# Where ScalarE builds the matrices of a path, and who adds the last early unit

### What does this kernel compute?

```python
D = _pairwise_euclidean(small, large)
R = _dtw_cost(D)      # r = d[i,j] + min(up, left, diag)
i_idx, j_idx, valid = _backtrack(R, T_small, T_large)
expanded = zeros((T_large, d)).at[j_idx].add(small[i_idx] * valid)
...
x = x + alignment(ctx_1024, layernorm(x))
# feed-forward part on y = layernorm(x), y_prev = y one token before
xr = mu_r * y + (1 - mu_r) * y_prev
xk = mu_k * y + (1 - mu_k) * y_prev
out = sigmoid(xr @ W_r) * (square(relu(xk @ W_k)) @ W_v)
x = x + out
```

### What was edited?

- Start: `first_deviation(g + 2)` (the sd of level g + 2) runs ahead of `column_terms` and `level_out`.
- Early units: while TensorE sums a block, ScalarE builds the first half of the next unit's `pm`; only the second half is interleaved with the copies of tiles.
- The last early unit (11) is no longer copied by ScalarE and added by a transfer; VectorE adds its tiles to `acc` from PSUM after the last backward step. `mid_norm(0)` waits for 11 accumulating transfers, not 12.
- The last count loads go out two from SyncE's and two from ScalarE's queue.
- The first late matrix is built in halves of 512 columns instead of 256 and 768, and the second part stands after `mid_norm(1)` instead of before `token_shift(0, 0)`. 5 filler matmuls of 10 are left ahead of it.

```diff
@@ -57,7 +57,7 @@
 EARLY = len(UNITS) - B
 STAGE_BLOCK = [P * c // TB for c in STAGES]
 
-UNITS_AT = {STAGE_BLOCK[u // B] - 1 - u % B: [u] for u in range(EARLY)}
+UNIT_AT = {STAGE_BLOCK[u // B] - 1 - u % B: u for u in range(EARLY)}
 BUILD_AFTER = {0: 1, 2: 2, 6: 3}
 EBANK = (2, 3, 6, 7)
 
@@ -311,6 +311,11 @@
             o = 2 * B * (n - 1) + B * h + b
             return d_written[o % 4], 16 * (o // 4 + 1)
 
+        def skewed(stage, b):
+
+            return bass.AP(cnt_scr.tensor, SEG * b * NT + SKEW * (SEG - 1) + P * STAGES[stage] + 1,
+                           [[NT - SKEW, SEG], [P * NT - 1, 2], [1, P * UC]])
+
         LATE = P + SKEW * SEG // 2
 
         def rows_needed(k):
@@ -431,10 +436,8 @@
                     sp.wait_ge(cnt_written[0], 16 * ((i + 1) // 2))
                     if stage:
                         sp.wait_ge(path_in_psum, stage)
-                    for b in range(B):
-                        src = bass.AP(cnt_scr.tensor, SEG * b * NT + SKEW * (SEG - 1) + P * STAGES[stage] + 1,
-                                      [[NT - SKEW, SEG], [P * NT - 1, 2], [1, P * UC]])
-                        sp.dma_start(cun[SEG * b:SEG * b + SEG], src).then_inc(cun_loaded, 16)
+                    for b in range(B if stage < len(STAGES) - 1 else B // 2):
+                        sp.dma_start(cun[SEG * b:SEG * b + SEG], skewed(stage, b)).then_inc(cun_loaded, 16)
             for g in range(FG):
                 sp.wait_ge(y_ready, FT * (g + 1))
                 sp.dma_start(out_h[g], acc[:, FT * g:FT * g + FT]).then_inc(y_written, 16)
@@ -534,7 +537,7 @@
             pool.wait_ge(choice_mapped, NBLK - 2)
             load_parts(0)
             load_parts(1)
-            for u in range(EARLY):
+            for u in range(EARLY - 1):
                 if u >= 1:
                     load_parts(u + 1)
                 tile = JT * UNITS[u][1]
@@ -544,11 +547,9 @@
                     pool.wait_ge(early_taken, JT * u + 4 * h + 4)
                     if u:
                         pool.wait_ge(early_added[h], 16 * u)
-                    if u == EARLY - 1:
-
-                        pool.wait_ge(cun_loaded, 16 * B * len(STAGES))
                     pool.dma_start(acc[:, tile + 4 * h:tile + 4 * h + 4], estage[h],
                                    accum_op=ALU.add).then_inc(early_added[h], 16)
+            load_parts(EARLY)
             load_parts(EARLY + 1)
 
             def low_mix(g, m, dst):
@@ -666,11 +667,11 @@
             take_rows(0)
             row_squares(0)
             for g in range(1, JT):
+                if g + 2 < JT:
+                    first_deviation(g + 2)
                 column_terms(g - 1)
                 if g >= 2:
                     level_out(g - 2)
-                if g + 2 < JT:
-                    first_deviation(g + 2)
                 take_level(g)
             column_terms(JT - 1)
             level_out(JT - 2)
@@ -753,6 +754,14 @@
                 if i >= 2:
                     act.wait_ge(cnt_in_psum, i - 1)
                 act.activation(hist[:, k % 2, 0:n], ring_bytes[:, at:at + n, 1:W + 1], ACT.Copy).then_inc(hist_ready, 1)
+                u = UNIT_AT.get(k)
+                more = u is not None and u % B < B - 1
+                if more:
+
+                    if u:
+                        act.wait_ge(early_in_psum, JT * u)
+                    for step in range(3):
+                        path_part(u + 1, 0, step)
                 act.wait_ge(cnt_in_psum, i + 1)
                 if i:
                     act.wait_ge(cnt_rounded, i)
@@ -764,13 +773,11 @@
                 act.wait_ge(cnt_taken, i + 1)
                 act.activation(cnt[:, k % 2, :, 0:n], cmid[:, :, 0:n], ACT.Identity, bias=magic[:, 1:2])\
                     .then_inc(cnt_rounded, 1)
-                for u in UNITS_AT.get(k, ()):
-                    if u % B < B - 1 and u:
-                        act.wait_ge(early_in_psum, JT * u)
+                if u is not None and u < EARLY - 1:
                     for m in range(JT):
                         take_early(u, m)
-                        if u % B < B - 1 and m < 3 * UC:
-                            path_part(u + 1, m // 3, m % 3)
+                        if more and m < 3 * (UC - 1):
+                            path_part(u + 1, 1 + m // 3, m % 3)
                 if k in STAGE_BLOCK[:-1]:
                     stage = STAGE_BLOCK.index(k)
                     act.wait_ge(path_in_psum, 1 + stage)
@@ -780,6 +787,13 @@
                         act.wait_ge(early_in_psum, JT * (B * stage - 1))
                     for step in range(3 * UC):
                         path_part(B * stage, step // 3, step % 3)
+
+
+            for a in range(2):
+                act.wait_ge(cnt_written[a], 16 * (NBLK // 2))
+            act.wait_ge(path_in_psum, len(STAGES) - 1)
+            for b in range(B // 2, B):
+                act.dma_start(cun[SEG * b:SEG * b + SEG], skewed(len(STAGES) - 1, b)).then_inc(cun_loaded, 16)
 
             def deviation(g):
                 act.wait_ge(stats2_ready, g + 1)
@@ -995,12 +1009,12 @@
                     last = pe.matmul(sums, identb[:, :], hist[:, k % 2, 0:n, j].unsqueeze(2).broadcast_to([P, n, 2]),
                                      start=False, stop=(j == W - 1))
                 last.then_inc(cnt_in_psum, 1)
-                for u in UNITS_AT.get(k, ()):
-                    early_expand(u)
+                if k in UNIT_AT:
+                    early_expand(UNIT_AT[k])
                 if k in STAGE_BLOCK[:-1]:
                     row_counts(STAGE_BLOCK.index(k))
             row_counts(len(STAGES) - 1)
-            busy(10, 5)
+            busy(5, 5)
 
             def expand(g):
                 b = g // GB
@@ -1012,7 +1026,7 @@
                     j = P * (n % JT)
                     for i in range(UC):
 
-                        pe.wait_ge(late_pm_ready, UC * (b + (n >= FT)) + i + 1)
+                        pe.wait_ge(late_pm_ready, UC * (b + (n >= 2 * FT)) + i + 1)
                         for h in range(2):
                             last = pe.matmul(ps[n % 2][:, :], pm[u % 2][:, i, j:j + P], parts[u % 2][:, i, h],
                                              start=(i == 0 and h == 0), stop=(i == UC - 1 and h == 1))
@@ -1199,6 +1213,13 @@
             dve.sem_clear(dve_step)
 
             steps[0] = 0
+
+            u = EARLY - 1
+            for m in range(JT):
+                n = JT * UNITS[u][1] + m
+                dve.wait_ge(early_added[m // 4], 16 * (EARLY - B))
+                dve.wait_ge(early_in_psum, JT * u + m + 1)
+                dve.tensor_tensor(acc[:, n], acc[:, n], ps[EBANK[m % 4]][:, :], ALU.add).then_inc(early_taken, 1)
             dve.wait_ge(path_in_psum, len(STAGES))
 
             dve.wait_ge(pm_ready, UC * EARLY)
@@ -1225,7 +1246,9 @@
             def mid(g):
                 if g % GB == 0:
                     for h in range(2):
-                        dve.wait_ge(early_added[h], 16 * (EARLY - B + g // GB + 1))
+                        dve.wait_ge(early_added[h], 16 * min(EARLY - B + g // GB + 1, EARLY - 1))
+                    if g // GB == B - 1:
+                        dve.wait_ge(early_taken, JT * EARLY)
                 for n in range(FT * g, FT * g + FT):
                     dve.wait_ge(exp_in_psum, n + 1)
                     dve.tensor_tensor(acc[:, n], acc[:, n], ps[n % 2][:, :], ALU.add)\
@@ -1236,7 +1259,7 @@
             def mid_norm(g):
                 if g == 0:
                     for h in range(2):
-                        dve.wait_ge(early_added[h], 16 * EARLY)
+                        dve.wait_ge(early_added[h], 16 * (EARLY - 1))
                 if g:
 
                     dve.wait_ge(t2_in_psum, FT * g)
@@ -1273,16 +1296,16 @@
                 dve.wait_ge(rv_ready, n + 1)
                 dve.tensor_tensor(acc[:, n], acc[:, n], sig[n % 2], ALU.add).then_inc(y_ready, 1)
 
-            build(0, 0, FW)
+            build(0, 0, 2 * FW)
             mid(0)
             mid_norm(0)
             border(0)
-            build(0, FW, N)
             token_shift(0, 0)
             token_shift(0, 1)
             border(1)
             mid(1)
             mid_norm(1)
+            build(0, 2 * FW, N)
             for g in range(FG):
                 if g + 1 < FG:
                     token_shift(g + 1, 0)
```

### Where does the old version spend its time?

How to read it: one execution, slowest core, us unless ns; L and a number is a source line. 1 busy time by engine, 2 the same in 40 slices (tenths; PEclk the granted TensorE clock), 3 DMA queues, 4 the chain that set the end, 5 groups by cost and what they waited for, 6 DMA issues and landing times.

```text
span 1408.8 us, 20495 instructions
## 1 busy us (share of the span) xinstructions
PE 903.0 (64%) x4228; PEld 641.9 (46%) x4230; DVE 1262.0 (90%) x9585; ACT 598.0 (42%) x899; POOL 189.2 (13%) x224
## 2 busy tenths in 40 slices
PE   6979998827634433331021354565567999999998
PEld 4844433403211112320010243554454888888886
DVE  7899999999999999999999999999963888686673
ACT  4645554324223332121011177475672565565553
POOL 6200000000000000000000001011011344344432
PEclk9999999968866676566555567687678999999999
DMA  8458664545468887545210147679476010010000
GB/s 319 64 114 161 111 141 85 126 68 126 77 138 237 218 228 183 78 101 202 76 35 20 41 105 176 173 175 215 115 174 147 16 49 28 31 60 31 31 28 34
DMA packets 199102, 159.62 MB, mean 113 GB/s; under 512 B 149152, under 2 KB 154272, under 8 KB 195904
## 3 DMA queue, kind: packets, MB, share of 16 engines
q1 hardware_dynamic: 171728, 73.61, 24.9%
q0 software_dynamic: 8048, 42.49, 13.0%
q10 hardware_dynamic: 19200, 42.21, 8.9%
HBM read 80.84 MB, written 52.28 MB: 94 GB/s over the span
## 4 chain that ended last, share of the span: by engine, by line
DVE 65%; PE 24%; ACT 4%; DMA 3%; issue 2%; POOL 2%; SPq 0%; POOLq 0%; ACTq 0%; DVEq 0%
DVE rrow L1154 19%; PE ps L1035 17%; DVE reg_b L1191 12%; DVE rrow L1150 11%; DVE reg_b L1195 8%; DVE reg_b L1158 5%; DVE reg_b L1162 5%; DVE mrow L1147 4%; PE ps L1017 2%; PE ps L995 1%; PE ps L887 1%; DMA reg_a<-reg_b 1%; DMA count_scratch<-cnt 1%; PE ps L1027 1%; DMA reg_b<-count_scratch 1%
## 5 line engine op out<-in xcount | busy, mean ns | idle before, releaser
L1191 DVE TENSOR_TENSOR_SCAN reg_b<-reg_b 128x33 fp8e4<-128x33 bf16 x1120 | 324.5, 290 | 1.9
L1154 DVE TENSOR_TENSOR_SCAN rrow<-mrow,rrow,reg_b 128x33 f32<-128x33 f32 x1120 | 319.8, 286 | 0.0
L899 PE MATMUL ps<-reg_a,reg_b 128*128 128x512 f32 x448 | 214.4, 623 | 18.6 <-ACT reg_b L639 17.8
L1147 DVE TENSOR_TENSOR mrow<-rrow 128x32 f32<-128x32 f32 x1120 | 215.6, 193 | 1.0 <-DVE reg_b L1162 0.3
L1195 DVE STREAM_SHUFFLE reg_b<-reg_b 128x1 bf16<-128x1 bf16 x1120 | 169.3, 151 | 0.0
L1150 DVE STREAM_SHUFFLE rrow<-rrow 128x1 f32<-128x1 f32 x1120 | 169.0, 151 | 0.0
L993 PE MATMUL ps<-reg_b,identb 128*128 128x128 f16 (+1 forms) x18 | 5.1, 283 | 230.6 <-ACT reg_b L755 230.6
L899 PEld LDWEIGHTS ps<-reg_a,reg_b 128*128 128x128 f32 x448 | 83.8, 197 | 115.0 <-issue 96.4
L652 ACT ACTIVATE reg_b<-reg_b,magic 128x2048 bf16<-128x2048 f16 (+1 forms) x18 | 35.2, 1957 | 225.7 <-DVEq L1146 211.2
L1158 DVE TENSOR_TENSOR reg_b<-rrow 128x64 fp8e5<-128x64 f32 x560 | 113.0, 202 | 0.0
L1162 DVE TENSOR_TENSOR reg_b<-mrow,rrow 128x64 fp8e5<-128x64 f32 x560 | 112.9, 202 | 0.0
(11 more groups left out here) (158 smaller groups left out, 2175.2 us busy)
## 6 DMA issues: line engine op xcount, KB each, us to landing
reg_b<-in_ctx SPq DMA_DIRECT2D x16, 1024.0 KB, 8.8
d_scratch<-reg_b ACTq DMA_DIRECT2D x64, 256.0 KB, 4.7
part_scratch<-halves ACTq DMA_DIRECT2D x32, 512.0 KB, 5.8
slot<-part_scratch POOLq DMA_DIRECT2D x16, 1024.0 KB, 11.5
reg_b<-d_scratch SPq DMA_DIRECT2D x56, 256.0 KB, 7.4
reg_a<-etmp POOLq DMA_DIRECT2D x12, 1024.0 KB, 7.5
reg_a<-reg_b POOLq DMA_DIRECT2D x12, 1024.0 KB, 9.3
choice_scratch<-reg_b ACTq DMA_DIRECT2D x16, 528.0 KB, 5.6
```

The costliest lines, as they stand in the source:

```text
L899: pe.matmul(ps[q % 4][:, :], ctxT[n % 2][:, k, P * b:P * b + P], xnT[:, k, N * b + C * h:N * b + C * h + C], start=(k == 0), stop=False)
L1147: dve.tensor_tensor(mrow[:, r, 0:W], rrow[:, (r - 1) % RR, 1:W + 1], rrow[:, (r - 1) % RR, 0:W], ALU.min).then_inc(dve_step, 1)
L1154: dve.tensor_tensor_scan(rrow[:, r, 1:W + 2], mrow[:, r, :], dring[:, k % 2, t % TB, :], rrow[:, r, 0:1], ALU.min, ALU.add).then_inc(dve_s ...
L1191: dve.tensor_tensor_scan(ring_out[:, t % RING, 1:W + 2], choice[:, t % RING, :], ring[:, (t + 1) % RING, 1:W + 2], ring[:, (t + 1) % RING, ...
```

### What were the times without the change?

| | |
|---|---|
| median of 3 runs | 1412.04 us |
| the profiled execution | 1410.51 us, span 1408.8 us |
| busy share: PE, DVE, ACT, POOL | 64%, 90%, 42%, 13% |
| granted TensorE clock, mean | 0.802 of full speed |
| chain that ended last: DVE, PE, ACT, DMA | 65%, 24%, 4%, 3% |
| busy in 960 to 1045 us: PE, DVE, ACT | 47.69, 84.58, 48.96 us |
| busy in 1045 to 1084 us: PE, DVE, ACT | 25.80, 6.59, 15.21 us |
| busy in 1110 to 1408 us: PE, DVE, ACT | 292.54, 210.36, 163.32 us |

### What happened to the run time?

Run time went down by 1.1%.

The changed kernel takes 1395.85 us (median of 3 runs, 1392.61 to 1396.55) against 1412.04 us: ratio 0.9893, 95% interval 0.9854 to 0.9932. Its profiled execution has a span of 1394.0 us against 1408.8, so the two traces have 14.8 us to share out.

What follows compares the result with a forecast made beforehand. Three stretches bound the end: the start, last backward step to first feed-forward product, and the TensorE-filled feed-forward part. Gains 4 + 10 + 2 = 16 us, less 1 to 2 us, gave 1397 us (range 1391 to 1405).

Steps and rivals of the forecast that it cites:

- The start: Before VectorE's 1,120 dependent steps: last sd moves into ScalarE's idle time, so VectorE's whole chain begins about 4 us earlier.
- ScalarE's lag: After the backward steps (1045.5), ScalarE reaches the last block's history only at 1052.73; the 7.2 us go, no more.
- three steps of 1.14 us for three units: Matrix steps of the last three early units now run while TensorE counts, some 9 us, more than the lag.
- The path copy: After the last backward step: the path copy falls 8 us ahead of 1070.74.
- transfers of parts that meet the count loads: Deduction of 1 to 2 us from the 16 us sum, for transfers of parts now meeting the count loads.
- The second queue: Middle stretch: sharing the four count loads over two queues gives about 0.8 us.
- Normalising: Began at 1082.6; wait for the last accumulating transfer of 12.64 us disappears, so it begins some 10 us earlier.
- the fewer fillers: Before the feed-forward part: fewer filler matmuls and changed rhythm could make TensorE enter it at its lower clock.
- The build's new place: Rest of the late matrix's build leaves the place before the token shift at 1087.48 for idle time: 2 us.
- The forecast's way to the other side: Feed-forward part: TensorE enters at lower clock, keeps it one group longer, ending near 1415 us; slower overall 0.03.
- The forecast's 18 us: Length of one feed-forward group (292.54 us over 16), for which TensorE might keep its lower clock longer.

### Why the total was right and three of its terms were not

The measured time, 1395.85 us, is 1.2 us from the forecast of 1397 and inside its range. The main cause is in the 30 us behind VectorE's last backward step: ScalarE is no longer late there, and the last early unit is no longer added by a transfer. From the last backward step to the end the profiled execution takes 349.0 us instead of 363.3. With only this undone, that ScalarE builds its matrices between the copies of tiles again, it takes 361.9, and with only the last unit added by a transfer again (and the count loads on one queue) 355.2, 5.2 us more than with one queue alone. The executions with the matrices put back spread over 11 us in two groups, and the profiled one is of the upper; over all nine the ratio to before is 0.9946 against 0.9893, so that the earlier matrices are worth some 7.5 us. The rest of the change leans on them: in the profile without them it brings the first product of the feed-forward part 6.5 us nearer to the last backward step (47.1 to 40.6), but loses 5.0 us again behind it.

**The start: 4 us forecast, nothing got that can be measured.** The forecast let the chain of VectorE begin about 4 us earlier and handed this on to the end; the handing on failed. The chain did begin earlier, by 5.5 us in the changed kernel's profile and by 2.9 to 4.2 in five kernels with the same start code, but the step took the start of a chain for its pace. VectorE had waited for no load before, and that was read as room; how much room was not looked up. SyncE issues 56 loads of level rows in a row, about 1 us each, until 96 to 97 us in either kernel, and VectorE now meets them: three waits, 4.9 us, so that the backward steps end 0.5 us earlier, inside the spread of 2.1 us that kernels with the same start show. With the old order put back the kernel has the same ratio to before (0.9893), and with 16 of the loads left out the waits are gone and the backward steps end 3 us earlier, while SyncE waits 27.5 us for levels instead of 0.9. The last of the idle time was removed and a queue behind it became the limit.

**ScalarE's lag: 7.2 us forecast, 7.0 got**, and right in its reason: the history is read 0.24 us behind the last backward step instead of 7.23. The forecast's three steps of 1.14 us for three units make 10.3 us and not 9, which is still more than the lag. ScalarE has 6.6 us in hand, so more speed there is worth nothing.

**The path copy: 8 us forecast, 9.9 got.** Removing the lag also took the count write out of the way of the transfers: they left some 11 to 14 us earlier, and the write took 2.4 us instead of 5.76. With the matrices put back alone it took 5.75 again, and in the five other experiments 2.4 to 3.1. That the nearness of the transfers makes the difference is read from this and was not tried by itself. The forecast took off 1 to 2 us for transfers of parts that meet the count loads. They do not meet: one load of parts leaves at 1039.41 us, the next at 1059.75, and the count loads between them, from 1054.39 on. The gain stops where TensorE's 8.47 us of tiles of the last unit and the row counts of 0.80 us become the path.

**The second queue: 0.8 us forecast, nothing got.** With all four loads on one queue the kernel takes 1396.14 us, and the path copy comes no later: the loads land while TensorE is on the tiles.

**Normalising: 10 us earlier forecast, 14.9 got** (1082.65 to 1067.73). Of the further 5 us, 1.9 are the path copy's and 0.5 the earlier last step. A wait of 3.4 us for the transfer went, as forecast; with the unit put back it is there again, 5.35 us. Beyond that, the first tiles of the late unit start 1.74 us behind the path copy instead of 3.68. In the kernel before, ten filler matmuls ran there at the lower clock (a mean granted clock of 0.58 from 1070 to 1076 us) and were not done when the matrix was; now five run at full clock. Their number is what counts for the start of the tiles: with the matrices put back the five ran at 0.50, and the tiles started 1.74 us behind the path copy all the same; the low clock then made the stretch to the reciprocal 0.8 us longer (8.28 against 7.46). The forecast named the fewer fillers only as a risk. Ten fillers in the changed kernel were not tried.

**The build's new place: 2 us forecast, nothing got.** This step failed too: it moved the rest of the build from its place before the token shift into idle time, at no cost. The first half, the token shift, is right: 9.96 us down to 7.91 from the reciprocal to the first product. But the idle time of VectorE was not TensorE's: TensorE needs the second half right there, and waits 1.8 us for it. The build also runs beside GpSimd and takes 1.38 and 1.64 us where it took 0.49 and 0.75. From the first product to the end the kernel takes 318.4 us instead of 316.2, and in the five other kernels that build the matrix in halves 319.9 to 321.2. With the matrix built in 256 and 768 columns again, the 768 ahead of the token shift, this stretch is 316.1 again, and the time is 1395.72 us: the same.

**The forecast's way to the other side**, a low clock in the first feed-forward group, is real but small. Around the wait for the second half TensorE goes through a stretch at 1.2 GHz: in the changed kernel ahead of it, with a mean granted clock of 0.57 over 4 us, and with the matrices put back longer, with 0.50 and 0.65 in two windows of 4 us behind it. There the part took 2.9 us more than in the changed kernel, and 5.0 more than before; part of that is waiting. The forecast's 18 us was at least three times too much. (That figure is a group's length, and it is also misread: 292.54 us is TensorE's busy time from 1110 us on, when the first group was under way; on the chain a group takes 19.4 us.)

So the forecast was 4 + 10 + 2 less 1.5, and the profile has 0.5 for the start, 16.4 from the last backward step to the first product (forecast 10 + 2), and 2.2 lost behind it, where nothing was forecast. That the total came within 1.2 us is in part luck: 4.4 us too little in the middle stood against 3.5 too much at the start.

### What carries over to other kernels?

An engine that starts earlier is only worth as much as the queue that feeds it has in hand: before counting such a gain, compare when each of the next waits was fulfilled with when it was asked for, since a wait of zero may have as little as half a microsecond in hand (here a start 5.5 us earlier met 4.9 us of new waits). Idle time of one engine is a free place for work only if nobody waits for that work, and if the neighbour on its memory port is quiet. When two parts of a change shorten the same stretch, undo each by itself: what either is worth depends on the other.

### What was not expected of the hardware?

- How long a load of level rows held SyncE went by what was ahead of it in the queue and not by its size. In the changed kernel the first three loads of 32 KB, in rows of 128 bytes, took 0.33 to 0.43 us each, and those behind the fourth, of the same size, 1.91 to 2.31 us; at 80.95 us one of 2 KB took 1.65 us behind four of 32 KB, and the three of 2 KB behind it 0.30 each. With 16 loads left out and pauses between the rest the median was 0.39 us instead of 1.03. 56 loads filled 61 us. The Trainium skill, "DMA: Bandwidth & Descriptors", section "Rules for kernel authors", says that spreading transfers over issuing engines saves only the sequencers' issue time. No run shows whether a second queue would shorten these loads.
- A write of 64 KB took 2.4 to 3.1 us when no transfer of 1 MB had been issued for some 12 us, and 5.75 us when two had left in the 7 us before it.
- The same VectorE instruction took 0.49 us with GpSimd idle and 1.38 us when it began inside a GpSimd subtraction.
- The forward and backward steps are alike from run to run to 0.1 us: 987.99, 988.04 and 988.09 us where no load was waited for.
